# A mixer's inner rows kept in their PSUM bank up to the norm's output

**Trace summary.** One profiled execution on the slowest core, in us unless ns is written; L12 is line 12 of the kernel. 1 busy time (PEld: TensorE's weight loads), 2 busy tenths in 40 slices (PEclk: granted clock), 3 DMA queues, 4 the chain that ended last, 5 costly groups with the idle time before them and its releaser, 6 DMA issues.

```text
span 234.1 us, 6414 instructions; the slowest of 8 cores (231.9 to 234.1 us)
## 1 busy us (share of the span) xinstructions
PE 219.6 (94%) x2483; PEld 172.5 (74%) x2483; DVE 179.9 (77%) x542; ACT 149.8 (64%) x260; POOL 136.8 (58%) x148
## 2 busy tenths in 40 slices
PE   6597999999999899999999999999999999999992
PEld 2256776888776777879999898655875578889992
DVE  1388786887858888878867986989869958777784
ACT  3347536997859896376665656279743799756641
POOL 2142842576695949699657651157902399937751
PEclk9999999999999999999999999999999999999999
DMA  5998639500000005000000000000000000000000
GB/s 134 262 369 248 187 119 267 227 3 1 0 4 0 3 0 182 0 3 3 3 0 3 0 4 0 3 3 0 3 3 0 3 4 1 3 3 0 25 0 25
DMA packets 7037, 12.28 MB, mean 52 GB/s; under 512 B 2272, under 2 KB 5088, under 8 KB 6496
## 3 DMA queue, kind: packets, MB, share of 16 engines
q1 hardware_dynamic: 6144, 10.48, 14.3%
q10 hardware_dynamic: 864, 1.40, 2.4%
HBM read 11.61 MB, written 0.26 MB: 51 GB/s over the span
## 4 chain that ended last, share of the span: by engine, by line
PE 66%; DVE 12%; POOL 8%; issue 5%; ACT 4%; DMA 3%; SPq 0%; DVEq 0%; ACTq 0%
PE set L1485 23%; PE bO L1541 12%; POOL work_mem L709 3%; PE set L1580 3%; POOL seq_mem L774 3%; DMA ident<-ident_dram 3%; DVE work_mem L1155 2%; PE set L1617 2%; PE set L1413 2%; PE set L1430 2%; PE set L1672 2%; PE set L1628 2%; PE set L1668 2%; PE set L1520 2%; PE set L1693 2%
## 5 line engine op out<-in xcount | busy, mean ns | idle before, releaser
L709 POOL TENSOR_TENSOR work_mem<-work_mem 128x512 f16<-128x512 f32 (+1 forms) x59 | 66.9, 1150 | 41.5 <-ACT work_mem L868 41.3
L859 ACT ACTIVATE work_mem<-set 128x512 f32<-128x512 f32 (+1 forms) x60 | 34.8, 579 | 24.9 <-PE set L1485 21.0
L1155 DVE TENSOR_TENSOR work_mem<-work_mem,set 128x512 f32<-128x512 f32 (+1 forms) x53 | 35.4, 670 | 15.3 <-PE set L1485 11.5
L868 ACT ACTIVATE work_mem<-work_mem 128x512 f16<-128x512 f32 (+1 forms) x60 | 36.0, 614 | 15.9 <-DVE work_mem L1155 8.6
L774 POOL TENSOR_TENSOR seq_mem<-work_mem,seq_mem 128x1024 f16<-128x1024 f32 x9 | 19.1, 2135 | 10.2 <-ACT seq_mem L953 9.7
L1541 PE MATMUL bO<-w2F1hi,work_mem 128*128 128x128 f16 x248 | 24.0, 219 | 0.7 <-POOL work_mem L709 0.7
L677 POOL TENSOR_TENSOR rstd<-vpe,neghalf 128x2 f32<-128x2 f32 x12 | 8.5, 706 | 17.9 <-DVE vpe L1038 17.9
L1541 PEld LDWEIGHTS bO<-w2F1hi,work_mem 128*128 128x128 f16 x248 | 17.1, 98 | 2.1 <-POOL work_mem L709 1.1
L1216 DVE SCALAR_TENSOR_TENSOR x<-bO,rgate,x 128x128 f32<-128x128 f32 x56 | 16.9, 345 | 1.8 <-PE bO L1541 1.3
L1174 DVE TENSOR_TENSOR work_mem<-work_mem,set 128x512 f32<-128x512 f32 (+1 forms) x24 | 15.4, 640 | 3.3 <-PE set L1520 3.0
L836 ACT ACTIVATE xn<-x,shift,rstd 128x128 f32<-128x128 f32 x24 | 10.6, 489 | 7.8 <-DVE shift L1052 7.7
(11 more groups left out here) (279 smaller groups left out, 596.3 us busy)
## 6 DMA issues: line engine op xcount, KB each, us to landing
conv_mem<-convw_dram SPq DMA_DIRECT2D x1, 2304.0 KB, 14.7
stage_mem<-w1g_dram SPq DMA_DIRECT2D x1, 1152.0 KB, 7.4
stage_mem<-w1u_dram SPq DMA_DIRECT2D x1, 1152.0 KB, 12.1
stage_mem<-w_dram SPq DMA_DIRECT2D x1, 1152.0 KB, 14.4
conv_mem<-spreadm_dram SPq DMA_DIRECT2D x1, 512.0 KB, 4.4
stage_mem<-w1g_dram SPq DMA_DIRECT2D x1, 448.0 KB, 10.0
stage_mem<-w_dram ACTq DMA_DIRECT2D x1, 448.0 KB, 12.2
stage_mem<-w1u_dram SPq DMA_DIRECT2D x1, 448.0 KB, 12.3
```

Source lines behind the costliest of these rows:

```text
L709: pool.tensor_tensor(ehh[1][:, g % HHDEEP, 0:w], eh[:, g % HDEEP, 0:w], ehh[0][:, g % HHDEEP, 0:w], ALU.subtract)\
L859: act.activation(eact[:, g % 2, 0:st.width], gate_of(g)[:, 0:st.width], func, scale=scale).then_inc(S["e_act_ready"], 1)
L868: act.activation(ehh[0][:, g % HHDEEP, 0:w], eh[:, g % HDEEP, 0:w], ACT.Copy).then_inc(S["e_hhi_ready"], 1)
L1155: return dve.tensor_tensor(dst, act_of(g), up, ALU.mult)
```

**Starting point.**

- median of 3 runs: 235.01 us (234.3 to 235.37)
- time of the profiled execution: 235.97 us
- its span, slowest core: 234.1 us (the cores: 231.9 to 234.1)
- granted TensorE clock: 0.998 to 1.000 of full speed on all cores
- busy: PE, DVE, ACT, POOL: 219.6, 179.9, 149.8, 136.8 us
- chain that ended last: PE 66%, DVE 12%, POOL 8%, issue 5%, ACT 4%, DMA 3%

**Task.**

```python
# X, A, B, C come from a projection, a causal convolution and a PReLU
Y_diag = jnp.einsum('bcln,bcsn,bhcls,bcshp->bclhp', C, B, Lmat, X)
...
Y_off = jnp.einsum('bcln,bchpn,bhcl->bclhp', C, states_off, state_decay_out)
out = (Y_diag + Y_off).reshape(Bsz, L, D_INNER)          # D_INNER = 256
u2 = jax.nn.gelu(u @ W_in2.T, approximate=False)
h = u2 * out
mu = jnp.mean(h, axis=-1, keepdims=True)
var = jnp.mean((h - mu) ** 2, axis=-1, keepdims=True)
hn = (h - mu) / jnp.sqrt(var + LN_EPS) * ln_g + ln_b
return hn @ W_in3.T
```

**Patch.** The product with the gate is written over `yd` in PSUM for both tiles, where before it went to `hm` in SBUF. The statistics read the bank, and the normalisation reads the bank and writes `hm` in SBUF; before, it worked on `hm` in place, over even and then odd columns. The bank is released by the normalisation of the second tile, where before the second product released it, and that release takes the place of the semaphore `hn_ready`, on which TensorE's transposes waited.

```diff
--- before.py
+++ after.py
...
@@ -1281,23 +1281,23 @@
                 ring_wait(dve, ("u2", q), 1)
                 ring_wait(dve, ("cum", q), 1)
                 yd, yoff = ring_of(("yd", q)), ring_of(("yoff", q))
-                ch.add(dve.tensor_tensor(hm[q][:, 0, :], yd[:, 0:INNER], u2[q][:, 0, :], ALU.mult))
+                ch.add(dve.tensor_tensor(yd[:, 0:INNER], yd[:, 0:INNER], u2[q][:, 0, :], ALU.mult))
                 dve.tensor_tensor(yo[:, q, :].rearrange("p (h d) -> p h d", d=HD), yoff[:, 0:INNER].rearrange("p (h d) -> p h d", d=HD),
                                   ed[:, 1, q, :].unsqueeze(2).broadcast_to([P, HEADS, HD]), ALU.mult).then_inc(ring_sem(("yoff", q)), 1)
                 ring_wait(dve, ("yoff", q), 1)
                 ch.link(dve.tensor_tensor(yd[:, INNER:2 * INNER], yd[:, INNER:2 * INNER], yo[:, q, :], ALU.add))
-                dve.tensor_tensor(hm[q][:, 1, :], yd[:, INNER:2 * INNER], u2[q][:, 1, :], ALU.mult).then_inc(ring_sem(("yd", q)), 1)
+                ch.add(dve.tensor_tensor(yd[:, INNER:2 * INNER], yd[:, INNER:2 * INNER], u2[q][:, 1, :], ALU.mult))
                 yield AT["hstats"][q]
-                ring_wait(dve, ("yd", q), 1)
-                moments(hm[q], hstats, seq_tiles(q))
+                ch.join()
+                inner = yd[:, :].rearrange("p (t c) -> p t c", t=ST)
+                moments(inner, hstats, seq_tiles(q))
                 variances(hstats, hmv, seq_tiles(q), hvpe, "hvar_ready")
                 yield AT["hn"][q]
                 dve.wait_ge(S["hrstd_ready"], q + 1)
                 for n, t in enumerate(seq_tiles(q)):
-                    row = hm[q][:, n, :].rearrange("p (c k) -> p k c", k=2)
-                    ins = dve.tensor_scalar(row, row, hmv[:, t, 0:1], hrstd[:, t:t + 1], ALU.subtract, ALU.mult)
+                    ins = dve.tensor_scalar(hm[q][:, n, :], inner[:, n, :], hmv[:, t, 0:1], hrstd[:, t:t + 1], ALU.subtract, ALU.mult)
                     if n:
-                        ins.then_inc(S["hn_ready"], 1)
+                        ins.then_inc(ring_sem(("yd", q)), 1)
                     else:
                         ch.add(ins)
                 yield AT["madd"][q]
@@ -1644,7 +1644,7 @@
                         pe.wait_ge(S["xs_ready"], q + 1)
                         nc.tensor.matmul(bank[:, 0:INNER], goff[:, q, :], xsd[:, q, :], start=True, stop=True).then_inc(S["yoff_ready"], 1)
                     if name == "hnT":
-                        pe.wait_ge(S["hn_ready"], q + 1)
+                        ring_wait(pe, ("yd", q), 1)
                         for k in range(2):
                             for t in range(ST):
                                 ins = nc.tensor.transpose(bank[:, k * SEQ + t * P:k * SEQ + (t + 1) * P], hm[q][:, t, k * P:(k + 1) * P], ident[:, :])
```

More of the change, by code:

```diff
@@ L256, in build @@
                  "seg_ready", "cum_ready", "u2_ready", "g_ready", "gm_ready", "xs_ready", "yd_ready", "yoff_ready",
-                 "hvar_ready", "hrstd_ready", "hn_ready", "hnT_ready", "y_ready", "x_biased", "wc_ready", "wchi_ready", "small_hi", "small_lo",
+                 "hvar_ready", "hrstd_ready", "hnT_ready", "y_ready", "x_biased", "wc_ready", "wchi_ready", "small_hi", "small_lo",
                  "b3_ready", "rate_ready", "own")
```

**Outcome.** The kernel needs nearly the same time, 0.31% more.

The changed kernel took 235.70 us (median of 13 runs, 235.08 to 236.56), the kernel before 234.83 us (13 runs, 234.30 to 235.49) in the same comparison: a ratio of 1.0031, 95% interval 1.0016 to 1.0046. Run once more beside the experiments it took 235.61 us (12 runs) against 234.97 us (23 runs): 1.0019, interval 0.9999 to 1.0039. It is slower by 0.2 to 0.3%, and its time lies inside the stated range of 234.2 to 236.0 us.

A forecast was written before the change was run, and what follows sets the result against it. TensorE, busy 94% of the span, was taken as the bound, with VectorE's work counting only on the chain of waits. Four second-sequence instructions added 0.04 to 0.08 us; the forecast was 235.1 us, between 234.2 and 236.0.

The forecast's parts named there:

- the sum: Six instructions cost about 0.1 us per sequence; only four, in the second, lie on the chain before the slack: 0.04 to 0.08 us.
- the longer hold of the bank: Bank held until the normalised rows exist; its next user on TensorE is issued behind the transposes anyway, so nothing new waits.
- the exchange of semaphores: Behind the normalisation one semaphore replaces another, with no wait added.
- the equal number of waits: The join before the statistics stands where the wait for the bank's release stood, so the waits stay as many.
- contiguous rows: Normalisation without the stride-two order would save at most some tens of ns, and behind the slack.
- 10 to 20 ns on each statistic and product: Extra price for the PSUM operand, estimated from operations of 433 ns writing PSUM and 425 ns writing SBUF.
- the same 10 to 20 ns on the normalisation: Normalisation reading PSUM, 413 ns before, was given the same 10 to 20 ns more for its PSUM operand.
- 0.2 us of slack in the second sequence: Normalisation ends at 84.64, TensorE takes its transposes at 84.86 after other work, so about 0.2 us is free there.
- the first sequence hides behind TensorE: While the first sequence's rows are normalised the chain lies on TensorE, so VectorE's extra time there costs nothing.
- gate products: TensorE's work said to carry the chain while the first sequence's rows are normalised, 2.59 us from 61.36.
- strongest way to slower: Statistics and normalisation cost 0.15 us more each as TensorE writes its banks, both sequences: about 236.4 us; slower had chance 0.11.

**Why the prediction was right, and where its steps were wrong.**

The time was rightly put near that of before: forecast 235.1 us, between 234.2 and 236.0, measured 235.7 against 234.8 (ratio 1.0031, interval 1.0016 to 1.0046). It is slower, a little and measurably, and three steps of the sum fell short. That the time lay in the range owes more to its width, 0.9 us on either side, than to the sum: this put the cost at 0.04 to 0.08 us, and 0.29 us were measured between VectorE's first product and the end of its last instruction.

**The main cause.** The normalisation reads its rows from PSUM: 535 ns for 128x256 in place of 413, twice for each sequence. Between 128 and 256 columns it costs 1.03 ns a column from PSUM (403 and 535 ns) and 0.52 from SBUF (340 and 407 ns). With the rows in SBUF again, and everything else of the change kept, the instruction took 407 ns, and the time from the first product to the end of VectorE's last instruction went back from 172.68 to 172.38 us (172.39 before). The Trainium skill, "VectorE: DVE Perf Modes", sections "Mode 2×_2P — use both read ports for one tensor" and "Why PSUM operands drop a tier", says that an fp32 instruction with one tensor source uses both SBUF read ports to take two elements a cycle, that PSUM has one read port for VectorE, and that a PSUM operand therefore leaves fp32 at one element a cycle. By that rule the trace agrees: the price of a column doubles, and nothing else changes.

**Right: what moved nothing.** The prediction held that the longer hold of the bank, the exchange of semaphores and the equal number of waits cost nothing, and that contiguous rows would save some tens of ns at most. The kernel that kept all of this with its rows in SBUF shows it: 172.38 us from VectorE's first product to the end of its last instruction, and 407 ns for the normalisation against 413. The prediction also put 10 to 20 ns on each statistic and product. A statistic took 417 ns from SBUF and 420 from PSUM, a product 425 ns written to SBUF and 432 written to PSUM. The two statistics and two products of the second sequence were the prediction's whole 0.04 to 0.08 us, and what they cost did not reach the time: from the first product to the first normalisation, and through the second sequence up to its normalisation, the steps were the same in both kernels (4.29 and 13.63 us).

**Wrong: the size of one term.** The prediction put the same 10 to 20 ns on the normalisation, from the difference between a sum and a product of two tensors (433 and 425 ns), of which one wrote PSUM and one SBUF. It was 122 ns. The rows of before could have shown it, had instructions of the same kind been compared: the product of `w3` with one scalar per partition, all in SBUF, took 277 ns for 128 columns, and the same form for 1 column 208 ns, so 0.54 ns a column; the one that reads PSUM (L1243, L1260) took 482 ns for 256 and 746 ns for 512 columns, 1.03 ns a column. With two tensor sources the memory made no such difference: 693 ns for 512 columns all in SBUF, with an f16 result (L1181), 686 ns with one source in PSUM (L1155). Groups of VectorE by line, before:

```profile
L1155 DVE TENSOR_TENSOR work_mem<-work_mem,set 128x512 f32<-128x512 f32 x50 | 34.2, 686 | 13.6 <-PE set L1485 9.8 <-ACT work_mem L859 2.2 <-POOL work_mem L709 1.0
...
L1052 DVE TENSOR_SCALAR shift<-mv,rstd 128x1 f32<-128x1 f32 x24 | 4.0, 208 | 2.0 <-POOL rstd L677 1.9
...
L1260 DVE TENSOR_SCALAR seq_mem<-set,slope 128x512 f32<-128x512 f32 x2 | 1.5, 746 | 0.0
...
L1243 DVE TENSOR_SCALAR conv_mem<-set,slope 128x256 f32<-128x256 f32 x2 | 1.0, 482 | 0.3 <-ACT set L880 0.3
...
L1181 DVE TENSOR_TENSOR work_mem<-work_mem 128x512 f16<-128x512 f32 x1 | 0.7, 693 | 0.0
...
L1005 DVE TENSOR_SCALAR w3g<-w,lng 128x128 f32<-128x128 f32 x2 | 0.5, 277 | 0.0
```

The timeline of VectorE, before and changed, second sequence (start us, us for both tiles). Before:

```profile
83.29 0.69 DVE L1155 TENSOR_TENSOR work_mem<-work_mem,set 128x512 f32<-128x512 f32 x1
83.89 0.75 DVE L1298 TENSOR_SCALAR seq_mem<-seq_mem,hmv,hrstd 128x256 f32<-128x256 f32 x2
84.54 0.70 DVE L1174 TENSOR_TENSOR work_mem<-work_mem,set 128x512 f32<-128x512 f32 x1
```

Changed:

```profile
83.17 0.69 DVE L1155 TENSOR_TENSOR work_mem<-work_mem,set 128x512 f32<-128x512 f32 x1
83.77 0.99 DVE L1298 TENSOR_SCALAR seq_mem<-set,hmv,hrstd 128x256 f32<-128x256 f32 x2
84.68 0.68 DVE L1174 TENSOR_TENSOR work_mem<-work_mem,set 128x512 f32<-128x512 f32 x1
```

The two normalisations take 0.24 us longer from start to end.

**Wrong: 0.2 us of slack in the second sequence.** The prediction let a slower normalisation vanish in this slack. It was read from the end of the normalisation (84.64 us) to TensorE's transposes on the chain (84.86 us). The timeline of TensorE has them 0.07 us earlier. Before:

```profile
84.48 0.38 PE L1485 MATMUL set<-xlo,w1uF0hi 128*128 128x256 f16 x2
84.79 0.63 PE L1650 MATMUL set<-ident,seq_mem 128*128 128x128 f32 x4
```

Changed:

```profile
84.36 0.38 PE L1485 MATMUL set<-xlo,w1uF0hi 128*128 128x256 f16 x2
84.91 0.63 PE L1650 MATMUL set<-ident,seq_mem 128*128 128x128 f32 x4 [0.16 <-DVE seq_mem L1298]
```

The transposes start 0.15 us behind the end of the normalisation in both (84.64 to 84.79, 84.76 to 84.91). What looked like slack was the hand-off itself. The changed row even names the wait. Of the 0.24 us, 0.19 reached the sum into x; 0.05 was taken up between the transposes and that sum.

**Wrong: the first sequence hides behind TensorE.** The prediction put the first sequence's cost at nothing, since the chain there lay on L1430, which the prediction called gate products. They are products whose result nobody reads, put there to keep TensorE busy while it would wait, and they cover only a part of the delay. The first sequence's transposes started 0.32 us behind the end of the normalisation before, and 0.14 us behind it in the changed kernel, which is a bare hand-off: 0.18 us of real slack against 0.26 us of delay in that profile. Here TensorE's fixed order matters. Behind the transposes of these rows (L1650) stand four more such products and the transposes of the second sequence's rows for its mixer (L1448), on which that whole mixer waits, so a late normalisation is handed on to work that doesn't need it. Timelines of VectorE (L1298) and TensorE, before:

```profile
62.74 0.73 DVE L1298 TENSOR_SCALAR seq_mem<-seq_mem,hmv,hrstd 128x256 f32<-128x256 f32 x2
...
63.79 0.60 PE L1650 MATMUL set<-ident,seq_mem 128*128 128x128 f32 x4
64.23 1.03 PE L1430 MATMUL set<-maskq,identb 128*128 128x512 bf16 x4
65.09 0.39 PE L1448 MATMUL bT<-ident,xn 128*128 128x128 f32 x2
...
66.84 0.27 PE L1604 MATMUL set<-xmhi,wchi 128*128 128x256 f16 x1
```

Changed:

```profile
62.52 0.99 DVE L1298 TENSOR_SCALAR seq_mem<-set,hmv,hrstd 128x256 f32<-128x256 f32 x2
...
63.65 0.63 PE L1650 MATMUL set<-ident,seq_mem 128*128 128x128 f32 x4
64.12 1.03 PE L1430 MATMUL set<-maskq,identb 128*128 128x512 bf16 x4
64.98 0.38 PE L1448 MATMUL bT<-ident,xn 128*128 128x128 f32 x2
...
66.73 0.27 PE L1604 MATMUL set<-xmhi,wchi 128*128 128x256 f16 x1
```

Counted from the start of the normalisation (62.74 and 62.52 us) the second sequence's convolution (L1604) starts after 4.10 and 4.21 us, 0.11 us later; as medians of the eight cores these are 4.10 with all rows in SBUF again and 4.21 with PSUM for the first sequence alone. With PSUM for the first sequence alone the time from VectorE's first product to the end of its last instruction was 172.50 us against 172.38: 0.12 us that the prediction had at nothing.

**The sum, corrected.** 0.11 us from the first sequence and 0.19 from the second make 0.30, against 0.29 us from VectorE's first product to its last end; the prediction had 0.04 to 0.08. Its strongest way to slower, 0.15 us more for each statistic and normalisation in both sequences because TensorE writes its banks meanwhile, was near in size for the normalisation (0.12) and wrong for the statistics (0.003). Its reason does not fit either: TensorE was busy for all of the 0.76 us in which the first sequence's two statistics read PSUM, and they hardly cost more, while the two normalisations took 0.99 us in both sequences, beside different work of TensorE. Averaged over all cores and runs the span grew by 0.35 to 0.40 us. The rest of the 0.87 us between the two medians lies in which core is slowest and when its first data come; nothing ties it to the change, and nothing excludes a small part.

**What to carry to other kernels.**

Before moving an operand to PSUM, look up the instruction's kind. Here those with two tensor sources, and statistics, cost almost the same from either memory; the one-source fp32 `tensor_scalar` between SBUF and SBUF pays double per column once it reads PSUM, and its price is read from rows of that kind, at two widths, not from a neighbour's. Take hand-offs off before you call a gap slack: it is slack only where the next instruction starts later than a usual hand-off behind its input. And where an engine's order is fixed, ask what is queued behind the instruction that comes late, for that work pays too.

**What the runs showed of the hardware that was not expected.**

The normalisation from SBUF slowed GpSimd. GpSimd's power for the next rows (L677) ran beside it in the first sequence, and took 0.80 us in place of 0.70 (0.79 or 0.80 on each of the eight cores before, 0.70 on each in the changed kernel). Timeline of GpSimd, before:

```profile
62.90 0.80 POOL L677 TENSOR_TENSOR rstd<-vpe,neghalf 128x2 f32<-128x2 f32 x1 [0.73 <-DVE vpe L1038]
```

Changed:

```profile
62.68 0.70 POOL L677 TENSOR_TENSOR rstd<-vpe,neghalf 128x2 f32<-128x2 f32 x1 [0.72 <-DVE vpe L1038]
```

All 12 uses of that line (shortest, median and longest ns), with the rows in SBUF again:

```profile
L677 POOL TENSOR_TENSOR rstd<-vpe,neghalf x12: 695/697/796, 5.9 to 206.7; 128x2 f32<-128x2 f32 x12
```

and with PSUM for the first sequence alone:

```profile
L677 POOL TENSOR_TENSOR rstd<-vpe,neghalf x12: 695/696/706, 6.0 to 206.6; 128x2 f32<-128x2 f32 x12
```

The long one goes exactly where the first sequence's normalisation reads PSUM. That is the 0.09 us by which the next shift came earlier in the changed kernel. It brought the sum into x of the first sequence forward by 0.10 us, counted from the normalisation (66.84 less 62.74 us before, 66.52 less 62.52 changed), but not the second sequence's mixer, which TensorE's order held back. The Trainium skill, "SBUF — State Buffer", section "Who interferes with whom", says that a VectorE instruction in a two-port mode holds the ports that it shares with GpSimd for its whole length and that the other engine blocks fully. The trace agrees that they collide, but only 0.1 us was lost while the two normalisations ran for 0.73 us (62.74 to 63.47) and the power began at 62.90; for this small instruction the measurement decides.
